# Two local-attention layers run as one sequence of 16 tiles, with each half's feed-forward inside the other half's tiles

### What does this kernel compute?

```python
    def shift_token(t):
        t1, t2 = jnp.split(t, 2, axis=-1)
        t2 = jnp.pad(t2, ((0, 0), (1, 0), (0, 0)))[:, :-1]
        return jnp.concatenate([t1, t2], axis=-1)

    def l2norm(t):
        return t / jnp.clip(jnp.linalg.norm(t, axis=-1, keepdims=True), 1e-12)

    def rotate_half(x):
        x1, x2 = jnp.split(x, 2, axis=-1)
        return jnp.concatenate([-x2, x1], axis=-1)

    def rotary_xpos(q, k):
        ...
        q = q * cos * scale + rotate_half(q) * sin * scale
        k = k * cos / scale + rotate_half(k) * sin / scale
        return (q, k)

    def local_attention(q, k, v):
        b, h, n, d = q.shape
        w = n // WINDOW
        bq = q.reshape(b, h, w, WINDOW, d) * QK_SCALE
        bk = k.reshape(b, h, w, WINDOW, d)
        bv = v.reshape(b, h, w, WINDOW, d)

        def look_around(t):
            p = jnp.pad(t, ((0, 0), (0, 0), (1, 0), (0, 0), (0, 0)))
            return jnp.concatenate([p[:, :, :w], p[:, :, 1:]], axis=3)
        bk, bv = (look_around(bk), look_around(bv))
        bt = jnp.arange(n).reshape(w, WINDOW)
        btp = jnp.pad(bt, ((1, 0), (0, 0)), constant_values=-1)
        btk = jnp.concatenate([btp[:w], btp[1:]], axis=1)
        sim = jnp.einsum('bhwid,bhwjd->bhwij', bq, bk)
        i = bt[:, :, None]
        j = btk[:, None, :]
        mask = (i < j) | (i > j + WINDOW) | (j == -1)
        sim = jnp.where(mask, -jnp.finfo(sim.dtype).max, sim)
        attn = jax.nn.softmax(sim, axis=-1)
        out = jnp.einsum('bhwij,bhwjd->bhwid', attn, bv)
        return out.reshape(b, h, n, d)

    def _layer(x, wqkv, qs, ksc, wo, lg, lb, w1, b1, w2, b2):
        b, n, _ = x.shape
        h = shift_token(x)
        qkv = h @ wqkv
        q, k, v = jnp.split(qkv, 3, axis=-1)
        to_heads = lambda t: t.reshape(b, n, HEADS, DIM_HEAD).transpose(0, 2, 1, 3)
        q, k, v = (to_heads(q), to_heads(k), to_heads(v))
        q = l2norm(q) * qs
        k = l2norm(k) * ksc
        q, k = rotary_xpos(q, k)
        o = local_attention(q, k, v)
        o = o.transpose(0, 2, 1, 3).reshape(b, n, INNER)
        x = x + o @ wo
        h = shift_token(x)
        mu = h.mean(-1, keepdims=True)
        var = h.var(-1, keepdims=True)
        h = (h - mu) / jnp.sqrt(var + 1e-05) * lg + lb
        h = h @ w1 + b1
        a, g = jnp.split(h, 2, axis=-1)
        h = a * jax.nn.gelu(g, approximate=False)
        x = x + h @ w2 + b2
        return x
    for l in range(DEPTH):
        x = _layer(x, wqkv[l], q_scale[l], k_scale[l], wo[l], ln_g[l], ln_b[l], w1[l], b1[l], w2[l], b2[l])
    return x
```

### What does the change do?

The two calls of `local` become one. One loop runs over 32 units, that is 16 tiles `n` of both layers, in the order layer 0 half 0, layer 0 half 1, layer 1 half 0, layer 1 half 1. The feed-forward of half-layer g (0 to 2) is done in the four tiles that follow it: its shift and statistics in the second of their units, its hidden layers and products in `u` = 12 + 8g, its addition to x one unit later, and after that the stream of layer 1's half (g < 2) is transposed and split. It works in six pieces of 256 tokens and 128 hidden columns, in banks 3 and 6 by turns, instead of three units of 512 tokens. The feed-forward of half-layer 3 comes after the last tile. At tiles 8 and 12 (`RESTART`) the pipeline of projections begins anew, as layer 1's halves become ready there. In every other tile the queries and keys of the next tile are transposed ahead of and right behind the value product of an even unit, instead of behind it and at the unit's end. GpSimd takes the norm's power ahead of the sum. The transposed probabilities use bank 2 alone instead of banks 2 and 3.

```diff
-        LOW_HEADS = (7, 8, 9, 10)
+        LATE = (("stream", 0), ("stream", 1), ("ff", 0), ("stream", 2), ("ff", 1), ("stream", 3), ("ff", 2), ("ff", 3))
+        NU = 2 * NT * DEPTH
+        RESTART = (0, 8, 12)
+        STREAM_BANK = (4, 3, 3, 3)
...
+                        if issued["out"]:
+                            pe.wait_ge(s["x3_added"], issued["out"])
+                        issued["k"] += 1
...
+                def turn_shifted(g):
+
+                    pe.wait_ge(s["xn_ready"], 2 * 8 + g + 1)
+                    pe.wait_ge(s["v3_ready"], HT * min(g + 2, 4))
+                    for k, t in enumerate(tiles(g % B)):
+                        last = pe.transpose(bank[6][:, k * P:(k + 1) * P], xn[:, t, :], ident)
+                    last.then_inc(s["xT_ps"], 1)
+
+                def hidden(g, i):
+
+                    h, c = divmod(i, CH3)
+                    n = 2 * CH3 * g + i
+                    if i == 0:
+                        pe.wait_ge(s["xlo_ready"], low_at("ff", g))
+                        pe.wait_ge(s["w3lo_ready"], 2 * (g // B) + 2)
+                    if i >= 2:
+                        pe.wait_ge(s["prod_ready"], n - 1)
+                    cols = slice((g % B) * S + h * 256, (g % B) * S + h * 256 + 256)
+                    for up in range(2):
+                        w_h, w_l = w3_parts(g // B, 4 * INNER + ((1 - up) * CH3 + c) * P, P)
+                        last = three(bank[3 + 3 * (i % 2)][:, up * 256:up * 256 + 256], w_h, w_l, x_hi[:, cols], x_lo[:, cols])
+                    last.then_inc(s["hid_ps"], 1)
+
+                def out_rows(g, h):
+
+                    layer = g // B
+                    if h == 0:
+                        if g == 0:
+                            pe.wait_ge(s["b2row_ready"], 1)
+                        pe.wait_ge(s["qkT_ready"], 2 * HT * min(g + 2, 4))
+                        pe.matmul(bank[5], ones3[:, :], b2row[:, layer, :].unsqueeze(1).to_broadcast([1, HT, P]),
+                                  start=True, stop=False)
+                    pe.wait_ge(s["prod_ready"], 2 * CH3 * g + CH3 * (h + 1))
+                    for k in (2 * h, 2 * h + 1):
+                        for c in range(CH3):
+                            last = pe.matmul(bank[5][:, k * P:(k + 1) * P], prod[:, c, k * P:(k + 1) * P],
+                                             wf[:, layer, INNER + c * P:INNER + (c + 1) * P],
+                                             start=False, stop=(k == HT - 1 and c == CH3 - 1))
+                    last.then_inc(s["out_ps"], 1)
+
+                def feed_forward(g):
+
+                    for i in range(4):
+                        hidden(g, i)
+                    out_rows(g, 0)
+                    hidden(g, 4)
+                    hidden(g, 5)
+
+                for k in range(DEPTH):
+                    last = pe.matmul(bank[3][0:1, k * P:(k + 1) * P], vec[:, V_B23 + k:V_B23 + k + 1], ident,
+                                     start=True, stop=True)
+                last.then_inc(s["b2row_ps"], 1)
                 for what in range(3):
                     proj(0, what)
                 proj(1, 0)
                 proj(1, 1)
                 turn_qk(0, 0)
-                turn_stream(layer, 1)
+                pe.wait_ge(s["b2row_ready"], 1)
+                turn_stream(1)
                 proj(1, 2)
                 turn_qk(0, 1)
                 pe.wait_ge(s["pool_set"], 6)
                 proj(2, 0)
                 sim(0)
-                turn_qk(1, 0)
                 proj(2, 1)
-                for u in range(2 * NT):
-                    t, odd = divmod(u, 2)
-                    if u + 1 < 2 * NT:
+                for u in range(NU):
+                    n, odd = divmod(u, 2)
+                    g, at = (u - 9) // 8, (u - 9) % 8 + 9
+                    fed = 0 <= g < 3
+                    restart = n + 1 if odd and n + 1 in RESTART else None
+                    if restart is None and u + 1 < NU:
                         sim(u + 1)
-                    if not odd and t + 2 < NT:
-                        proj(t + 2, 2)
-                    if u >= 1:
-                        pv(u - 1)
-                    if odd and t > 0:
-                        out3(t - 1)
-                    if not odd and 0 < t < NT - 1:
-                        turn_qk(t + 1, 0)
-                    turn_p(u)
                     if not odd:
-                        if t + 3 < NT:
-                            proj(t + 3, 0)
-                        if t + 1 < NT:
-                            turn_qk(t + 1, 1)
-                    elif t + 3 < NT:
-                        proj(t + 3, 1)
-                    if u == 11:
-                        shift(0)
-                    if u == 14:
-                        turn_x(8 + layer, jf, 0)
-                pv(2 * NT - 1)
-                def hid_w(e, c, up):
-                    return w3_parts(layer, 4 * INNER + ((1 - up) * CH3 + c) * P, P)
-
-                units = [(0, b, c) for b in range(B) for c in range(CH3)]
-                hidden3(layer, units, hid_w, 0)
-                hidden3(layer, units, hid_w, 1)
-                out3(NT - 1)
-                shift(1)
-                feed_forward3(layer, units, hid_w, 2)
-                if layer == 0:
-                    turn_stream(1, 0)
+                        turned = n + 1 < 2 * NT and n + 1 not in RESTART
+                        if turned:
+                            turn_qk(n + 1, 0)
+                        if n + 2 < 2 * NT and not headed(n + 2, 1):
+                            proj(n + 2, 2)
+                        if u >= 1:
+                            pv(u - 1)
+                        if turned:
+                            turn_qk(n + 1, 1)
+                        turn_p(u)
+                        if n + 3 < 2 * NT and not headed(n + 3, 2):
+                            proj(n + 3, 0)
+                        if n + 1 in RESTART:
+                            proj(n + 1, 0)
+                            out3(n - 1)
+                            proj(n + 1, 1)
+                        if fed and at == 12:
+                            feed_forward(g)
+                        continue
+                    pv(u - 1)
+                    if fed and at == 11:
+                        turn_shifted(g)
+                    if fed and at == 13:
+                        out_rows(g, 1)
+                    if restart is None:
+                        if n > 0:
+                            out3(n - 1)
+                        turn_p(u)
+                        if n + 3 < 2 * NT and not headed(n + 3, 2):
+                            proj(n + 3, 1)
+                    else:
+                        m = restart
+                        proj(m, 2)
+                        turn_p(u)
+                        proj(m + 1, 0)
+                        proj(m + 1, 1)
+                        turn_qk(m, 0)
+                        proj(m + 1, 2)
+                        turn_qk(m, 1)
+                        proj(m + 2, 0)
+                        sim(u + 1)
+                        proj(m + 2, 1)
+                    if fed and at == 9:
+                        shift(g)
+                    if fed and at == 13 and g < B:
+                        turn_stream(g + B)
+                pv(NU - 1)
+                out3(2 * NT - 1)
+                shift(3)
+                turn_shifted(3)
+                feed_forward(3)
+                out_rows(3, 1)
...
+            def take_shifted(g):
+
+                layer, b = divmod(g, B)
+                act.wait_ge(s["xT_ps"], late_at("ff", g))
+                act.activation(ytmp[:, b, :], bank[6], ACT.Identity, bias=vec[:, V_LB + layer:V_LB + layer + 1],
                                scale=vec[:, V_LG + layer:V_LG + layer + 1]).then_inc(s["hF_ready"], 1)
-                act.wait_ge(s["hF_ready"], 2 * layer + b + 1)
+                act.wait_ge(s["hF_ready"], g + 1)
                 act.activation(half(x_hi, b), ytmp[:, b, :], ACT.Copy).then_inc(s["xhi_ready"], 1)
...
+            def feed_forward(g):
+
+                for i in range(2 * CH3):
+                    h, c = divmod(i, CH3)
+                    act.wait_ge(s["hid_ps"], 2 * CH3 * g + i + 1)
+                    v = V_B1G + (g // B) * CH3 + c
+                    act.activation(gate[:, c, h * 256:h * 256 + 256], bank[3 + 3 * (i % 2)][:, 0:256], ACT.Gelu, bias=vec[:, v:v + 1])\
                         .then_inc(s["gate_ready"], 1)
...
+                for u in range(NU):
+                    n, odd = divmod(u, 2)
+                    g, at = (u - 9) // 8, (u - 9) % 8 + 9
+                    fed = 0 <= g < 3
+                    if not odd:
+                        turned = n + 1 < 2 * NT and n + 1 not in RESTART
+                        if turned:
+                            take_qk(n + 1, 0)
+                        if n + 2 < 2 * NT and not headed(n + 2, 1):
+                            take_v(n + 2)
+                        if u >= 1:
```

(222 more changed lines are left out.)

388 lines of the change are left out of this document (158 added, 230 removed).

### Where does the old version spend its time?

How to read it: one execution, slowest core, us unless ns; L and a number is a source line. 1 busy time by engine, 2 the same in 40 slices (tenths; PEclk the granted TensorE clock), 3 DMA queues, 4 the chain that set the end, 5 groups by cost and what they waited for, 6 DMA issues and landing times.

```text
span 874.2 us, 11642 instructions
## 1 busy us (share of the span) xinstructions
PE 651.1 (74%) x4149; PEld 549.5 (63%) x4149; DVE 472.7 (54%) x1222; ACT 349.8 (40%) x733; POOL 352.6 (40%) x324
## 2 busy tenths in 40 slices
PE   5787289737898777357699845986888667888767
PEld 4586189735795576245499734964777545667755
DVE  6784601317755423246233448757887635788643
ACT  2551066414643132022222124733666422667531
POOL 5100674636001666302755353216666201666301
PEclk9998599878998899658899986997999878899988
DMA  5040389530000466300688430111010000101000
GB/s 218 1 115 1 124 289 373 159 91 1 1 1 3 151 197 198 98 1 9 229 276 300 139 109 0 55 36 32 19 25 19 1 0 13 25 19 25 7 0 25
DMA packets 49858, 73.96 MB, mean 85 GB/s; under 512 B 4892, under 2 KB 35434, under 8 KB 49546
## 3 DMA queue, kind: packets, MB, share of 16 engines
q0 software_dynamic: 13344, 44.05, 15.0%
q1 hardware_dynamic: 36458, 29.17, 11.2%
HBM read 57.61 MB, written 11.93 MB: 80 GB/s over the span
## 4 chain that ended last, share of the span: by engine, by line
PE 48%; DVE 17%; issue 11%; ACT 9%; DMA 8%; POOL 7%; SPq 0%; DVEq 0%; POOLq 0%; ACTq 0%
PE ps L590 5%; PE ps L788 4%; PE ps L771 3%; PE ps L762 3%; PE ps L962 3%; PE ps L579 3%; DMA y_rows<-ysb 2%; PE ps L765 2%; POOL yg L1424 2%; DMA xsl<-xs_rows 2%; PE ps L507 2%; DVE e_sb L1670 2%; DVE mx L1667 2%; POOL xs_rows L1412 2%; DMA wring<-in_w,widx 2%
## 5 line engine op out<-in xcount | busy, mean ns | idle before, releaser
L1351 POOL TENSOR_TENSOR rstd<-ve,mhalf 128x4 f32<-128x4 f32 x20 | 20.5, 1026 | 254.2 <-DVE ve L1516 254.2
L1399 POOL DMA_INDIRECT wring<-in_w,widx x96 | 91.2, 950 | 56.6 <-PE ps L788 37.2
L788 PE MATMUL ps<-wring,prod 128*128 128x128 f32 (+1 forms) x484 | 70.2, 285 | 3.5 <-DVE prod L1899 2.2
L1899 DVE TENSOR_TENSOR prod<-gate,ps 128x384 f32<-128x384 f32 (+2 forms) x48 | 23.7, 493 | 79.4 <-ACT gate L1198 79.3
L788 PEld LDWEIGHTS ps<-wring,prod 128*128 128x128 f32 (+1 forms) x484 | 62.7, 199 | 5.8 <-DVE prod L1899 4.2
L590 PE MATMUL ps<-v_bd,pT 128*128 128x144 f32 x480 | 64.9, 292 | 1.6 <-ACT pT L1088 1.6
L590 PEld LDWEIGHTS ps<-v_bd,pT 128*128 128x128 f32 x480 | 62.3, 196 | 2.3 <-ACT pT L1088 2.3
L1907 DVE COPY ysb<-ps 128x128 f32<-128x128 f32 x96 | 26.0, 286 | 62.7 <-PE ps L788 53.9
L1462 POOL TENSOR_TENSOR rn<-ssq,mhalf 128x16 f32<-128x16 f32 x16 | 46.6, 2911 | 30.0 <-DVE ssq L2031 30.0
L1424 POOL DMA_INDIRECT yg<-y_rows,pos x40 | 38.0, 950 | 49.4 <-issue 45.7
L1460 POOL TENSOR_TENSOR qk<-r 128x1024 f32<-128x1024 f32 x14 | 33.0, 2354 | 52.5 <-DVE r L2020 52.5
(11 more groups left out here) (282 smaller groups left out, 1729.1 us busy)
## 6 DMA issues: line engine op xcount, KB each, us to landing
xsl<-xs_rows SPq DMA_DIRECT2D x20, 256.0 KB, 5.2
y_rows<-ysb SPq DMA_DIRECT2D x20, 256.0 KB, 3.8
v_mix<-v_all SPq DMA_DIRECT2D x28, 128.0 KB, 2.3
xs_rows<-xsl SPq DMA_DIRECT2D x8, 256.0 KB, 3.5
wring<-in_w,widx POOLq DMA_INDIRECT x96, 5.3
w_raw<-in_w SPq DMA_DIRECT2D x2, 768.0 KB, 4.7
ctx_rep<-in_ctx_rep SPq DMA_DIRECT2D x1, 1280.0 KB, 8.4
aw<-in_aw SPq DMA_DIRECT2D x1, 1024.0 KB, 10.5
```

Of the source, the lines that this page charges most:

```text
L788: last = pe.matmul(y_of(nb_), a, w[0:r, c0 + c * P:c0 + (c + 1) * P], start=(c == 0), stop=(c == CH[m] - 1))
L1399: pool.indirect_dma_start(w_slot(m, n)[:, 0:WIDTH[m]], None, w, bass.IndirectOffsetOnAxis(widx[:, b, j:j + 1], 0)).then_inc(s_w[n % RING[m ...
```

### How long did it take before?

| what | value |
|---|---|
| time, median of 3 runs | 873.32 us (867.6 to 876.68) |
| the profiled execution: time | 875.99 us |
| its span | 874.2 us |
| PE / DVE / ACT / POOL busy | 651.1 / 472.7 / 349.8 / 352.6 us |
| chain that ended last | PE 48%, DVE 17%, issue 11%, ACT 9%, DMA 8%, POOL 7% |
| mean granted TensorE clock | 0.869 of full speed |

### Did it help?

New time over old: 1.013, so slower.

| what | before | after |
|---|---|---|
| time, median of 4 runs each | 872.92 us | 885.29 us (881.54 to 888.21) |
| ratio to the kernel before | | 1.013 (95% interval 1.0088 to 1.0172) |
| span of the profiled execution | 874.2 us | 883.8 us |
| mean granted TensorE clock | 0.869 | 0.865 |

A forecast was written before the change was run, and what follows sets the result against it. The prediction took order and waits, at a full TensorE clock, to set the pace, with no engine full. Its terms, -56 - 7 + 33 + 24 - 8 = -14 us, gave 859 us, between 843 and 876 us.

The forecast's parts named there:

- each feed-forward inside a tile: Three feed-forwards moved into tiles: 6.9 us of pieces plus about 4 us each, 33 us added in all.
- all the rest: In each feed-forward inside a tile: normalisation, splits and two activation-table loads, about 4 us.
- The restarts: Layer 1 restarts its projections once per half; partly hidden under the preceding tile, 12 us each, 24 us added.
- The forecast's way to the other side: Feed-forwards 16 us, restarts 17 us each, tiles still 11.05 us: 892 us; slower by over 1% had chance 0.13.
- its first condition: In the way to the other side: each feed-forward holds up its tiles for 16 us instead of 11.
- the forecast's 56 us: Boundary of the layers: 30.4 us of feed-forward and 25.4 us of restart, 55.8 us, disappear as a block.
- The faster tile: Steady tiles of the local layers: 10.5 us instead of 11.05, over some 14 tiles 8 us less.
- The end: After the last tile only one half's feed-forward is left; three units at 2.3 us leave, about 7 us less.
- the forecast's own sum: Whole kernel: -56 - 7 + 33 + 24 - 8 = -14 us, giving 859 us.

### Why was the prediction wrong?

A step is here the time from one unit's last softmax product on VectorE to the next unit's; a block is one half's feed-forward, done in one piece inside a tile; a restart is the place where the projections begin anew, as one of layer 1's halves becomes ready.

**The main cause.** The merged run is slower because each half's feed-forward, put into the tiles as one block in the program order of TensorE, ScalarE and VectorE, overlaps with little: the three blocks cost 36 us. With only the blocks left out, the changed kernel took 849.05 us (one run) instead of 885.29 us, and the three steps that held them fell from 13.3, 18.1 and 13.4 us to 4.3 us. At the full clock a block lengthened its step by 9.0 us, 27 us in three. That is more than the 7.65 us by which TensorE was busier in it; only the first two of the block's six pieces found room, in the step before. The other 9 us of the 36 us came with a lower granted TensorE clock in the changed kernel's execution, and that the blocks bring it about is not shown. That it is the lump, and not the work, was shown on the third block: spread two pieces at a time over three units, with the same work, its step fell from 12.9 to 4.2 us and the kernel by 5.4 us (878.96 to 873.53 us, both with the Gelu of the three blocks replaced by Identity). No stream waits for that feed-forward. For the first two blocks spreading was not tried; a later end of theirs would put off layer 1's streams and so the restarts.

**The step that failed.** The forecast took 11 us for each feed-forward inside a tile: 6.9 us of pieces, three units of 2.3 us as the kernel before shows them, and 4 us for all the rest. Measured were 12.0 us for a block (36 us in three: 9.0 us at the full clock and 3.0 us with the lower clock), and about 7 us on top for its shift, statistics, normalisation and splits, 19 us in all. The forecast had the right picture, that the tile's chain stands still, but both terms were too small, and the lower clock was not among them. The chain of the kernel before had already shown that 4 us would not do for the rest: from layer 0's last addition to x it took 8.5 us through the second half's shift, statistics, normalisation and transposes to the next piece of the feed-forward, at a mean clock of 0.73.

```profile
705.00 0.30 DVE x L2056
...
713.48 0.80 PE ps L507
```

In the changed kernel the three steps that hold a normalisation took 12.0, 8.7 and 8.4 us, where the kernel with the early transposes alone has 3.4 to 4.2 us. VectorE's 0.30 us instructions took 0.52 to 3.20 us next to GpSimd's; what they took beyond 0.30 us adds up to 9.1 us in the three, about half of what these steps grew by. "SBUF — State Buffer" of the Trainium skill, section "Who interferes with whom", says that VectorE and GpSimd share a pair of ports, that a VectorE instruction in a mode that uses both its ports contends with GpSimd for them, whoever issues first keeping the pair for its whole instruction while the other is blocked, and that `tensor_scalar` can take such a mode. The trace agrees: the slow instructions, all of them `tensor_scalar` from SBUF to SBUF, ended within 0.05 us of GpSimd's. With GpSimd's weight split moved behind the normalisation the 3.20 us became 0.30 us and the step 9.1 us; the time of the whole kernel did not change measurably (881.99 us, 1.0136 of the kernel before, where the changed kernel's ratio is 1.013).

**The balance of the merging.** Against a kernel that has only the early transposes (861.24 us), the merged one has 38.0 us less at the boundary of the layers (a step of 57.8 against 19.9 us) and 4.4 us less at the end (35.1 to 30.7 us). In the tiles it has 14.9 us more in the last four steps of layer 0 (21.5 to 36.4 us) and 52.3 us more in layer 1 (76.5 to 128.7 us): 67.1 us paid for 42.4 us saved. Of the 67.1 us, 36.0 us went with the blocks (27.2 and 101.9 us are left of 36.4 and 128.7). Of the other 31 us some 10 us are the second restart, and the remaining 21 us are put down to the three normalisations and what belongs to them; that share is worked out, not measured by itself.

**The restarts.** 12 us each were forecast. With the last four tiles reading layer 1's first half again, so that they needed no second restart, its step fell from 19.2 to 3.5 us, while the units ahead took back some 4.5 us: 10 us net by the trace (844.1 against 849.05 us, one run each, which by themselves show nothing). This term was about right for the second restart; the first was not tried by itself. The forecast's way to the other side had 16 us for a feed-forward, 17 us for a restart and no faster tile: only its first condition came true. At the boundary of the layers the step shrank by 39.0 us (58.8 to 19.9 us), where the forecast's 56 us with one restart of 12 us paid back make 44 us: a second, smaller miss.

**What held.** The faster tile was forecast at 10.5 us and is 10.44 us; alone, in the old order of layers, the early transposes made the kernel 1.4% faster (861.24 us, ratio 0.986, 0.9806 to 0.9915). The end got 7.1 us shorter (37.8 to 30.7 us), as forecast; the kernel with the transposes alone has 35.1 us there, at a clock of 0.90 where the other two have 0.84 and 0.83. With 19 us for each feed-forward instead of 11 us the forecast's own sum, -56 - 7 + 57 + 24 - 8, is +10 us; +12.4 us was measured. As the 7 us in the 19 us are worked back from the same traces, this says that the parts add up and is no proof of its own.

**A theory that fell on the way.** ScalarE loads the Gelu table and then the Exp table in each block, 1.28 us each in the trace, and the chain of the profile runs through both loads. Yet with Identity in Gelu's place, and so without the loads, a block at the full clock took 12.9 us instead of 13.3 us: other waits ended nearly as late, by the order of the program those for VectorE's softmax and TensorE's pieces. "ScalarE: Activation LUTs" of the Trainium skill, section "What ACT_TABLE_LOAD costs", gives 1283 ns for a load, as here; what it costs the kernel depends on who waits for ScalarE, and here that was nearly nobody.

### What carries over to other kernels?

Work that is moved from between two stages into a stage is not hidden by that alone. As one block in the order of every engine it cost here 9.0 us at the full clock, more than its work on TensorE in that step; the one feed-forward that was cut into pieces between the tile's steps cost 3.3 us instead of 9.1 us. And the work that prepares it can be slower than alone when it meets other work: 3.20 us for a 0.30 us instruction here. Price such a move by the step that it will lengthen, not by busy shares: before the change the engines were at 65 to 83% in a steady tile, which looks like room, and still a block at the full clock lengthened its step by 9 us (13.3 against 4.3 us). And time the parts of a change apart: one part of this one was worth 1.4%, and the other lost about twice that.

### What did the runs show of the hardware?

- VectorE `tensor_scalar` instructions of 0.30 us, from SBUF to SBUF, took 1.25, 1.80 and 3.20 us beside GpSimd instructions of 2.35, 1.90 and 3.42 us and ended with them; the same operation with an input in PSUM took 0.33 us at the same time.
- The clock of TensorE falls inside such a merged loop and not only at its edges. Before the second feed-forward TensorE stood idle for 4.4 us, to 748.06 us, waiting for the normalised input, and the granted clock went from 1.00 to 0.50 (from 2.4 to 1.2 GHz); it was back at 1.00 from 757 to 760 us, and after another 2.2 us without a matmul, to 760.58 us, it was at 0.50 again in the block. By stretches of the kernel after:

```profile
742.00:745.00 3.00, 1.64 (x15) 1.45 (x13) 2.48 (x5) 1.17 (x4) 2.92 (x3) 1.00 0.02 3
745.00:748.00 3.00, 0.00 (x0) 0.00 (x0) 3.00 (x8) 0.00 (x0) 1.75 (x1) 0.89 0.00 0
748.00:751.00 3.00, 2.94 (x14) 2.94 (x15) 0.68 (x3) 1.11 (x4) 0.00 (x0) 0.50 0.00 0
...
763.00:766.00 3.00, 3.00 (x7) 1.37 (x7) 0.48 (x1) 0.47 (x1) 0.00 (x0) 0.50 0.00 0
```

A block took 18.1 us at a mean granted clock of 0.72 and 13.3 us at 1.00, though in that block TensorE waited 2.1 us at the same place. Which block it hits differs: the second in the profiled execution of the changed kernel, the first (18.0 us) in the one with the split moved, none in the one with Identity.
